# A transformer layer on eight cores: casts that wait for items, outputs ahead of features, and projections in 64 rows of TensorE

### What is the reference?

```python
x = x + 0.5 * ffn(layernorm(x))       # gated: silu(x Wg) * (x Wu), then Wd; weights int32 / 127
x = x + attn_block(layernorm(x))
x = x + 0.5 * ffn(layernorm(x))       # the same weights again

def attn_block(x):                    # linear attention with random features, 16 heads of 64
    q, k = scale * heads(x @ Wq), scale * heads(x @ Wk)
    v = heads(x @ Wv)
    def phi(u):                       # omega is 128 x 64
        z = u @ omega.T               # the row's |u|^2 / 2 cancels with the maximum
        return exp(z - max(z)) / sqrt(128) + 1e-6
    # causal: S += phi(k)^T v, out = phi(q) S / (phi(q) sum(phi(k)) + 1e-6)
    h = layernorm(x + out @ Wo, eps=1e6)
    return relu(h @ W1 + b1) @ W2 + b2
```

### What was edited?

- Cast pieces: the GpSimd program issues 9 instead of 10 of them in the first gate/up pass, 4 instead of 5 behind it, and 15 instead of 13 in the first attention block; in the attention blocks each waits until the projection of its step's item has been done.
- VectorE's order in a step from the second block on: output scaling (tail), state, features; before it was features, state, output scaling.
- From the second block on each head's projection uses the 64 rows of TensorE that hold it (rows 0 to 63 or 64 to 127) and the half of omega that is not zero, 128 columns each; the first head goes to bank P_PS, the second to T_PS. Both banks are taken by each item, so that a projection waits for the exponentials of the item before it (before: of the item two before). The two banks are one tensor of 1,024 columns, and the row maximum reads both.
- In the first pass the transposes of the second input block come one by one in ticks 1 to 3, not all in tick 1, with three stand-in matmuls less between them.

```diff
--- before.py
+++ after.py
@@ -112,9 +112,13 @@
 
 
         d_ps = [es.enter_context(nc.psum_tensor(f"d_ps{j}", [128, 512], F32)) for j in range(4)]
-        a_ps = [es.enter_context(nc.psum_tensor(f"a_ps{j}", [128, 512], F32)) for j in range(4)]
-        a_bf = [t.bitcast(BF16) for t in a_ps]
-        P_PS, T_PS, M1_PS, M2_PS = a_ps
+        pt_ps = es.enter_context(nc.psum_tensor("pt_ps", [128, 1024], F32))
+        M1_PS = es.enter_context(nc.psum_tensor("m1_ps", [128, 512], F32))
+        M2_PS = es.enter_context(nc.psum_tensor("m2_ps", [128, 512], F32))
+        P_PS, T_PS = pt_ps[:, 0:512], pt_ps[:, 512:1024]
+        pt_bf = pt_ps.bitcast(BF16)
+        a_ps = [P_PS, T_PS, M1_PS, M2_PS]
+        a_bf = [pt_bf[:, 0:1024], pt_bf[:, 1024:2048], M1_PS.bitcast(BF16), M2_PS.bitcast(BF16)]
         T_BF, M1_BF = a_bf[1], a_bf[2]
         big_f = big.bitcast(F32)
         qkv_f = qkv.bitcast(F32)
@@ -146,6 +150,7 @@
         s_wo, s_y, s_b2x = sem("s_wo"), sem("s_y"), sem("s_b2x")
         s_w1, s_relu, s_w2, s_w2x = sem("s_w1"), sem("s_relu"), sem("s_w2"), sem("s_w2x")
 
+        s_pk2 = sem("s_pk2")
         s_pk, s_rm, s_exp, s_feat = sem("s_pk"), sem("s_rm"), sem("s_exp"), sem("s_feat")
         s_ftr, s_dlt, s_fme, s_sacc = sem("s_ftr"), sem("s_dlt"), sem("s_fme"), sem("s_sacc")
         s_a, s_am, s_o, s_sb = sem("s_a"), sem("s_am"), sem("s_o"), sem("s_sb")
@@ -450,29 +455,42 @@
 
 
 
-        def p_of(t):
-            return T_PS if t >= FX and t % 2 else P_PS
 
         def pe_proj(e, t):
             if t % 32 == 0:
                 e.wait_ge(s_qke, 16 * (t // 32 + 1))
                 e.wait_ge(s_om, 16)
-            if t > FX:
-                e.wait_ge(s_exp, t - 1)
-            elif t > 0:
+            if t > 0:
                 e.wait_ge(s_exp, t)
-            ps = p_of(t)
-            e.matmul(ps[:, 0:256], q_of(t), omT[:, :], start=True, stop=True)
-            e.matmul(ps[:, 256:512], k_of(t), omT[:, :], start=True,
-                     stop=True).then_inc(s_pk, 1)
+            if t < FX:
+                e.matmul(P_PS[:, 0:256], q_of(t), omT[:, :], start=True, stop=True)
+                e.matmul(P_PS[:, 256:512], k_of(t), omT[:, :], start=True,
+                         stop=True).then_inc(s_pk, 1)
+            else:
+                e.matmul(P_PS[:, 0:128], q_of(t)[0:64, :], omT[0:64, 0:128],
+                         start=True, stop=True)
+                e.matmul(T_PS[:, 0:128], q_of(t)[64:128, :], omT[64:128, 128:256],
+                         start=True, stop=True)
+                e.matmul(P_PS[:, 128:256], k_of(t)[0:64, :], omT[0:64, 0:128],
+                         start=True, stop=True).then_inc(s_pk2, 1)
+                e.matmul(T_PS[:, 128:256], k_of(t)[64:128, :], omT[64:128, 128:256],
+                         start=True, stop=True).then_inc(s_pk, 1)
 
         def dve_rowmax(e, t):
             e.wait_ge(s_pk, t + 1)
+            if t >= FX:
+                e.wait_ge(s_pk2, t + 1 - FX)
             if t >= 2:
                 e.wait_ge(s_exp, t - 1)
-            e.tensor_reduce(nmax[:, (t % 2) * 4:(t % 2) * 4 + 4],
-                            p_of(t)[:, :].rearrange("p (a b) -> p a b", a=4),
-                            axis=AX.X, op=ALU.max, negate=True).then_inc(s_rm, 1)
+            if t < FX:
+                e.tensor_reduce(nmax[:, (t % 2) * 4:(t % 2) * 4 + 4],
+                                P_PS[:, :].rearrange("p (a b) -> p a b", a=4),
+                                axis=AX.X, op=ALU.max, negate=True).then_inc(s_rm, 1)
+            else:
+                e.tensor_reduce(nmax[:, (t % 2) * 4:(t % 2) * 4 + 4]
+                                .rearrange("p (h a) -> p h a", h=2),
+                                bass.AP(pt_ps, 0, [[1024, 128], [512, 2], [128, 2], [1, 128]]),
+                                axis=AX.X, op=ALU.max, negate=True).then_inc(s_rm, 1)
 
         def act_exp(e, t):
             o = (t % 3) * 512
@@ -483,9 +501,12 @@
 
                 e.wait_ge(s_fxb[(t - 3) % 4], 16 * ((t - 3 - FX) // 4 + 1))
             for j in range(4):
+
+                src = j * 128 if t < FX else (j % 2) * 512 + (j // 2) * 128
+                m = j if t < FX else (j % 2) * 2 + j // 2
                 r = e.activation(ftm[:, o + j * 128:o + (j + 1) * 128],
-                                 p_of(t)[:, j * 128:(j + 1) * 128], AF.Exp,
-                                 bias=nmax[:, (t % 2) * 4 + j:(t % 2) * 4 + j + 1])
+                                 pt_ps[:, src:src + 128], AF.Exp,
+                                 bias=nmax[:, (t % 2) * 4 + m:(t % 2) * 4 + m + 1])
             r.then_inc(s_exp, 1)
 
         def dve_feat(e, t):
@@ -666,12 +687,15 @@
                 if 0 <= i - back < 32:
                     dve_mask(e, t0 + i - back)
             else:
-                if 0 <= i - 1 < 32:
+
+                if 0 <= i - 1 < 32 and b < FX_BLOCK:
                     dve_feat(e, t0 + i - 1)
+                if 0 <= i - back - 2 < 32:
+                    dve_tail(e, t0 + i - back - 2, t0 + min(i - 1, 32))
                 if 0 <= i - 2 < 32:
                     dve_state(e, t0 + i - 2)
-                if 0 <= i - back - 2 < 32:
-                    dve_tail(e, t0 + i - back - 2, t0 + min(i - 1, 32))
+                if 0 <= i - 1 < 32 and b >= FX_BLOCK:
+                    dve_feat(e, t0 + i - 1)
             if b < 3:
                 if s + 5 in LN_STEP:
                     dve_ln_stats(e, LN2, b + 1, LN_STEP.index(s + 5))
@@ -690,7 +714,9 @@
                 i = s // 2
                 if s % 2 == 0 and 0 <= i - 5 < 32 and (b < 3 or i - 5 < 24):
                     pool_state(e, 32 * b + i - 5)
-                if (b == 0 and s % 5 == 1 and s < 62) or (b == 1 and s % 5 == 1 and s < 20):
+                if s % 5 == 1 and (b == 0 or b == 1 and s < 20):
+
+                    e.wait_ge(s_pk, 32 * b + min(i + 1, 32))
                     cast_piece(e)
                 if b > 0 and s in (8, 16, 24, 32):
                     pool_b2(e, b - 1, s // 8 - 1)
@@ -863,14 +889,14 @@
                     pool_ln_rstd(e, LN2, 0, i // 2)
                 if i in (9, 11, 13, 15):
                     pool_ln_rstd(e, LN1, 3, (i - 9) // 2)
-                if i % 12 in (1, 3, 5, 8, 10):
+                if i % 8 in (1, 4, 6):
                     e.wait_ge(s_up, 48 + i)
                     cast_piece(e)
             for i in range(4):
                 e.wait_ge(s_d, 96 + 12 * i + 4)
                 cast_piece(e)
-            for i in range(5):
-                e.wait_ge(s_qk, 3 * i + 1)
+            for i in range(4):
+                e.wait_ge(s_qk, 4 * i + 1)
                 cast_piece(e)
             for b in range(NB):
                 pool_attn(e, b)
@@ -1023,10 +1049,12 @@
             def first(k):
                 if k == 1:
                     busy(16)
-                    for j in range(4):
-                        pe_ln_transpose(e, LN1, 1, j, j)
-                        if j < 3:
-                            busy(3)
+                    pe_ln_transpose(e, LN1, 1, 0, 0)
+                    busy(3)
+                    pe_ln_transpose(e, LN1, 1, 1, 1)
+                    busy(3)
+                if k in (2, 3):
+                    pe_ln_transpose(e, LN1, 1, k, k)
                 pe_ln_tick(e, LN1, 2, k, 48, 8, 5)
             side = Ticks(first)
             held = {}
@@ -1173,9 +1201,8 @@
             e.wait_ge(s_const, 48)
 
             def first(k):
-                if k == 1:
-                    for j in range(4):
-                        act_ln_evict(e, LN1, 1, j, j)
+                for j in ((), (0, 1), (2,), (3,))[k] if k < 4 else ():
+                    act_ln_evict(e, LN1, 1, j, j)
                 act_ln_tick(e, LN1, 2, k, 48, 8, 5)
             side = Ticks(first)
             for bb, i in first_pass:
```

### What did one profiled run look like?

One profiled execution on the slowest core, in us unless ns is written; L12 is line 12 of the kernel. 1 busy time (PEld: TensorE's weight loads), 2 busy tenths in 40 slices (PEclk: granted clock), 3 DMA queues, 4 the chain that ended last, 5 costly groups with the idle time before them and its releaser, 6 DMA issues.

```text
span 1795.7 us, 29867 instructions; the slowest of 8 cores (1781.7 to 1795.7 us)
## 1 busy us (share of the span) xinstructions
PE 1764.9 (98%) x9312; PEld 839.6 (47%) x9312; DVE 782.0 (44%) x1697; ACT 444.2 (25%) x983; POOL 184.4 (10%) x355
## 2 busy tenths in 40 slices
PE   8999999999999979999999999999999999999999
PEld 4444444444455434444444444444544444444444
DVE  5344116511686334656465433567533110431331
ACT  3112002202554135322331430233241130110110
POOL 3011102100011011102001000101001100000000
PEclk9999999999999989999999999999999999999999
DMA  9999999999999587777555765746666564544543
GB/s 192 234 219 211 202 185 183 199 217 174 213 197 196 163 151 170 173 186 201 154 150 162 212 193 177 199 151 162 174 194 197 166 181 152 170 158 153 199 152 107
DMA packets 198903, 324.57 MB, mean 181 GB/s; under 512 B 125792, under 2 KB 125920, under 8 KB 198752
## 3 DMA queue, kind: packets, MB, share of 16 engines
q1 hardware_dynamic: 185936, 277.49, 54.2%
q0 software_dynamic: 12240, 44.11, 18.5%
q10 hardware_dynamic: 576, 1.05, 0.2%
HBM read 311.12 MB, written 52.43 MB: 202 GB/s over the span
## 4 chain that ended last, share of the span: by engine, by line
PE 93%; DMA 3%; DVE 1%; SPq 1%; issue 1%; ACT 0%; POOL 0%; DVEq 0%; ACTq 0%; POOLq 0%
PE d_ps L912 36%; PE d_ps L969 30%; PE d_ps L946 17%; PE a_ps L1059 2%; PE d_ps L1059 2%; DMA ring<-gu_b 2%; SPq L406 1%; DMA x_tm<-xin 1%; PE a_ps L563 1%; PE a_ps L465 1%; PE a_ps L466 1%; DMA ffm<-ftm 1%; PE a_ps L589 0%; PE a_ps L517 0%; PE a_ps L594 0%
## 5 line engine op out<-in xcount | busy, mean ns | idle before, releaser
L969 PE MATMUL d_ps<-ring,big 128*128 128x512 bf16 x2176 | 488.1, 380 | 0.0
L969 PEld LDWEIGHTS d_ps<-ring,big 128*128 128x128 bf16 x2176 | 207.5, 98 | 233.1 <-issue 1.9
L1123 ACT ACTIVATE th_t<-d_ps 128x512 f32<-128x512 f32 x192 | 114.9, 598 | 620.0 <-PE d_ps L912 616.7
L912 PE MATMUL d_ps<-fmX,ring 128*128 128x512 bf16 x1136 | 261.1, 379 | 3.9 <-DMA ring<-gu_b 3.9
L912 PE MATMUL d_ps<-fmZ,ring 128*128 128x512 bf16 x1152 | 255.7, 379 | 0.0
L1240 DVE SCALAR_TENSOR_TENSOR th_t<-th_t,d_ps 128x512 f32<-128x512 f32 x192 | 131.5, 685 | 210.7 <-ACT th_t L1123 210.2
L486 ACT ACTIVATE ftm<-a_ps,nmax 128x128 bf16<-128x128 f32 x512 | 146.4, 369 | 241.4 <-DVE nmax L473 230.7
L912 PE MATMUL d_ps<-fmY,ring 128*128 128x512 bf16 x768 | 169.7, 379 | 0.0
L912 PEld LDWEIGHTS d_ps<-fmZ,ring 128*128 128x128 bf16 x1152 | 110.7, 98 | 126.1
L912 PEld LDWEIGHTS d_ps<-fmX,ring 128*128 128x128 bf16 x1136 | 107.4, 98 | 120.8 <-issue 4.5
L946 PE MATMUL d_ps<-fmX,ring 128*128 128x512 bf16 x640 | 145.4, 382 | 10.8 <-ACT fmX L416 10.8
(11 more groups left out here) (88 smaller groups left out, 1399.0 us busy)
## 6 DMA issues: line engine op xcount, KB each, us to landing
ring<-gu_b SPq DMA_DIRECT2D x144, 512.0 KB, 4.2
ring<-w_b SPq DMA_DIRECT2D x128, 512.0 KB, 4.2
ring<-d_b SPq DMA_DIRECT2D x72, 512.0 KB, 4.9
w_b<-w_f POOLq DMA_DIRECT2D x32, 512.0 KB, 10.8
ring<-gu_i POOLq DMA_DIRECT2D x24, 512.0 KB, 12.7
gu_b<-ring SPq DMA_DIRECT2D x24, 512.0 KB, 22.1
ring<-q_b SPq DMA_DIRECT2D x16, 512.0 KB, 6.0
ring<-k_b SPq DMA_DIRECT2D x16, 512.0 KB, 3.9
```

What stands on the lines that cost most here:

```text
L912: r = e.matmul(d_ps[bank][:, :], ring[:, so + g * 1024 + k * 128:so + g * 1024 + (k + 1) * 128], xT[:, k * 512:(k + 1) * 512], start=(k == ...
L969: r = e.matmul(d_ps[t][:, :], lhs[:, o:o + 128], ring[:, so + i * 512:so + (i + 1) * 512], start=(s == 0 and i == 0), stop=(s == n_slots - ...
L1123: e.activation(th_t[:, (n % 2) * 512:(n % 2 + 1) * 512], d_ps[2 * (n % 2)][:, :], AF.Tanh, scale=TANH_SC).then_inc(s_tanh, 1)
```

### How long did it take before?

| what | us |
|---|---|
| profiled execution, its own time | 1797.32 |
| its span on the slowest core (all cores 1781.7 to 1795.7) | 1795.7 |
| TensorE busy | 1764.9 (98%) |
| VectorE busy | 782.0 (44%) |
| ScalarE busy | 444.2 (25%) |
| GpSimd busy | 184.4 (10%) |
| TensorE idle ahead of the first W1 matmul (L946), released by ScalarE's scaling | 10.8 |
| TensorE idle ahead of output matmuls (L589), released by VectorE's scaling L613 | 5.2 in 7 waits |
| TensorE idle ahead of gate/up matmuls (L912), released by a weight load | 3.9 in 2 waits |
| projection matmuls L465 and L466, 128 each, mean duration of one | 0.275 |

### Did it help?

The edit saved 0.58% of the run time.

| | before | after |
|---|---|---|
| median of the runs without the disturbed ones, us | 1794.32 (3 runs) | 1783.48 (4 runs) |
| profiled execution: span of the slowest core | 1795.7 | 1783.7 |
| spans of all cores | 1781.7 to 1795.7 | 1778.9 to 1783.7 |
| mean granted TensorE clock of the cores | 0.996 to 0.999 | 0.999 to 1.000 |

The ratio is 0.9942 with a 95% interval of 0.9924 to 0.9959: 10 us less by the ratio, 11 us by the medians. (Disturbed runs, one to three in most series, of 1839 to 2122 us and in changed and unchanged kernels alike, are left out here and in every ratio and median core, but not in the other times; with them the two medians are 1796.76 and 1783.66 us.) In the profiled executions the slowest core gained 12 us, the quickest before, core 3, gained 0.1 us (1781.7 to 1781.6).

A forecast was written before the change was run, and what follows sets the result against it. The prediction took TensorE, busy 98% of the span, as the bound. Its terms, 9 + 5 + 3 - 4 + 1 = 14 us off 1794.3, gave a forecast of 1780 us, range 1768 to 1793.

The forecast's parts named there:

- First term: Start of the first W1 pass: holding back two GpSimd weight casts shortens TensorE's wait and slow clock, 9 us gain.
- Second term: Projections: four matmuls of half width and half rows take 0.11 us instead of 0.22 over 96 items, 5 us gain.
- Third term: Output matmuls: putting outputs ahead of features on VectorE saves 3 us of the 5.2 us wait for the scaled output.
- Fourth term: Block 1 projections: about 7 items wait some 0.6 us for the exponentials of the item just before, 4 us loss.
- Fifth term: Start of the kernel: one triple of busywork matmuls goes, 0.6 us gain, entered as 1 in the sum.

### Why the forecast of 14 us less came near in its sum and was wrong in its terms

The measured outcome, a ratio of 0.9942 (10 us less by the ratio, 11 by the medians, where 14 were forecast), has one main cause: GpSimd's weight casts no longer go out in bursts just when TensorE needs the DMA engines. With the cast part alone the kernel took 0.9907 of its time, 16.7 us less, at least what the whole change gave, and the wait of 10.8 us ahead of W1 was gone. The order on VectorE gave some 10 us more (0.9845 with both), and the new projection took back over half of what the two had given.

**First term: casts, 9 us expected.** The mechanism was right: two casts behind the transposes of W1's input made the transposes hold their queue for 22.1 us, TensorE stood idle for 10.8 us on the slowest core, and its granted clock was then 0.54 for 4 us, close to half, its level of 1.2 GHz. With these two casts alone held back the wait was gone on all cores and the time 9 us shorter, as expected. What was missing is the other burst: three casts within 1.5 us at 427 us, ahead of the first attention block, for which the trace before already showed 3.9 us of waits for gate/up weights on the slowest core. The prediction left that row out. It is worth nearly as much again: the whole cast part gave 16.7 us. How much of that second half belongs to the waits and how much to the wider placing is not settled (with the waits alone 0.9926, with both 0.9907, intervals that overlap). The transposes were not slow by themselves: with only those two casts held back they kept their queue for 7.0 to 7.9 us on the eight cores, where it had been 14.5 to 22.1.

**Second term: half rows, 5 us gain expected, 9 us loss measured.** This is the step that failed, and its sign with it. The forecast took the streamed columns for the cost: two heads side by side in the array, 0.11 us instead of 0.22. They do run side by side; two matmuls start 3 ns apart and the next two 66 ns after the first. But ahead of them, behind a matmul of 128 rows, there is a gap of 96 ns, and the next matmul of 128 rows starts 218 ns after the first of 64, though 128 columns twice need some 107 ns at the pace of the large matmuls (0.213 us for 512). In both places the weight load, which otherwise runs beside the matmul ahead, starts only 4 ns before its own. So two gaps of about 0.1 us are paid for 0.11 us saved: from the last large matmul to the scores 0.530 us instead of 0.434. With the same four matmuls on full rows it was 0.439, and the median span of the cores 9.0 us shorter. The Trainium skill (TensorEngine Tiling (Array Packing), Key Properties) says "Mode switching requires drain: Changing tiling mode (not just tile) drains the TensorE". The trace agrees with a drain: a gap of 96 ns where the rows change from 128 to 64, and about 110 ns where they change back. The same list has tiles working in parallel, and with starts 3 ns apart the trace agrees there too; it is that a switch comes with every item that decides.

**Third term: order on VectorE, 3 us expected of 5.2.** The sign was right, the size too small. The output scaling no longer stands behind the features, which wait for the exponentials; TensorE's waits for it (4.5 to 6.6 us on the cores with the casts alone) went to none, and the median span fell by 10.5 us, a part of it through the clock that no longer gives way and another through the overlap of matmuls that each wait had broken. The forecast counted only the idle time of the profile. Discounting a wait whose cause the new order removes outright was caution without a reason in the rows.

**Fourth term: the wait for the exponentials, 4 us loss expected.** Right: the projection waited 2.3 to 5.6 us on the cores for the exponentials of the item before, in 4 to 8 waits (forecast: 7 of 0.6 us), all in the second attention block. Without it, and with two matmuls for four, the median span was 3.1 us shorter.

**Fifth term: fewer stand-in matmuls at the start, 0.6 us expected.** Nothing that can be measured: the change without its new projection had 0.9851, and casts with order alone, with the old first pass, 0.9845. The profile after shows a new wait of 1.4 us for the evicted transposes there.

**The sum** came near by luck, because errors cancelled: casts and order together gave some 16 us more than was put down for them (28 us by their ratio instead of 12), and the half rows turned 5 us of gain into 9 of loss. These measured parts add up to some 16 us, not 10: they were measured beside a kernel before that took 1799 to 1801 us, and the whole change beside one that took 1794. That core 3 ended where it began shows it best: in the profiled executions it had only 5.0 us of the W1 wait to win, was 6.1 us ahead at 657 us, and lost 6.0 of them to its later items. The slowest core had the longest waits (10.8 and 3.9 us), kept 12 us, and the time is the slowest core's.

### What carries over to other kernels?

Look at where asynchronous work in program order has nothing to wait for: several casts or copies fall out together, and what they hit is the transfer that the bottleneck engine needs next. Tie each to the progress of the bottleneck engine. Before a small matmul is cut to a part of the array, set the columns saved against two switches a group. Here two pairs between full-size matmuls lost. An estimate from the distances above: a further pair costs 66 ns on half rows and 111 on full ones, so four pairs in a row would break even; no run tried it. And read the waits of every core, since the one that sets the time may be the only one with much to win.

### What did the runs show of the hardware?

- Matmuls of 64 rows in the two halves of the array start 3 ns apart, but a group of them between matmuls of 128 rows has a gap of 96 ns ahead and about 110 ns behind. At the switch the weight load starts 4 ns before its matmul; between matmuls of 128 rows it started 214 ns before.
- Two casts of 512 KB output each, issued just behind the first two of four DMA transposes, made the four hold their queue for 14.5 to 22.1 us on the eight cores; with these two held back and nothing else changed it was 7.0 to 7.9 us.
- A wait of 10.8 us was followed by 4 us at a granted clock of 0.54, and waits of 2.4 and 3.6 us for loads, with 3.6 us of work between them, by 0.72 over 10 us. Even a wait with the clock at full cost 0.16 us more than its idle time, the overlap with the matmul ahead (0.379 us from its start to its end against 0.216 to the next start). So a wait costs more than its own length.
